# Inverse roots of two layer norms: a power and one Newton step on GpSimd instead of a bit seed on VectorE and three Newton steps

## The diff under test

Both norms' variances, seeds and inverse roots are now made by GpSimd. The variance is raised to the power -0.5 by a `pow` with a tile of exponents, and one Newton step follows. VectorE's `ln_seed` and its two calls are gone; GpSimd itself waits for the squares (and, for the second norm, for the gate parts of the tile before, which are GpSimd's own). The semaphore of the chain counts 7 steps instead of 16. The group norm of layer 0 keeps its seed and Newton steps on VectorE.

```diff
-    RSQRT_STEPS = 16
+    RSQRT_STEPS = 7
...
+        exponent = sb("exponent", [P, 4])
...
+            nc.gpsimd.memset(exponent[:, :], -0.5)
             nc.gpsimd.memset(halves[:, :], 1.5).then_inc(consts_made, 1)
...
             def ln_rsqrt(k, m):
+
+                pool.wait_ge(squared[k], m + 1)
+                if k == 1 and m:
+                    pool.wait_ge(parted, m)
+                step, base = rsqrt_step[k], RSQRT_STEPS * m
+                var, square, half, scale = (rsm[k][:, i, :] for i in range(4))
+                nc.gpsimd.tensor_scalar(var, tsq[k][:, :], 1.0 / C, LN_EPS, ALU.mult, ALU.add).then_inc(step, 1)
+                pool.wait_ge(step, base + 1)
+                nc.gpsimd.tensor_tensor(scale, var, exponent[:, :], ALU.pow).then_inc(step, 1)
+                nc.gpsimd.tensor_scalar(half, var, -0.5, None, ALU.mult).then_inc(step, 1)
+                pool.wait_ge(step, base + 3)
+                nc.gpsimd.tensor_tensor(square, scale, scale, ALU.mult).then_inc(step, 1)
+                pool.wait_ge(step, base + 4)
+                nc.gpsimd.tensor_tensor(square, square, half, ALU.mult).then_inc(step, 1)
+                pool.wait_ge(step, base + 5)
+                nc.gpsimd.tensor_tensor(square, square, halves[:, :], ALU.add).then_inc(step, 1)
+                pool.wait_ge(step, base + 6)
+                nc.gpsimd.tensor_tensor(scale, scale, square, ALU.mult).then_inc(step, 1)
                 s = [rsm[k][:, i, :] for i in range(4)]
-                assert rsqrt_newton(nc.gpsimd, s, rsqrt_step[k], RSQRT_STEPS * m, 4, halves[:, :]) == RSQRT_STEPS
...
-            def ln_seed(k, m):
-                dve.wait_ge(squared[k], m + 1)
-                if k == 1 and m:
-                    dve.wait_ge(parted, m)
-                s = [rsm[k][:, i, :] for i in range(4)]
-                v.tensor_scalar(s[0], tsq[k][:, :], 1.0 / C, LN_EPS, ALU.mult, ALU.add).then_inc(rsqrt_step[k], 1)
-                dve.wait_ge(rsqrt_step[k], RSQRT_STEPS * m + 1)
-                rsqrt_seed(v, s, rsqrt_step[k], RSQRT_STEPS * m, 1)
...
-                    if j == 3:
-                        ln_seed(0, n - 1)
...
-                    if j == 5:
-                        ln_seed(1, n - 3)
```

## The computation

```python
def _ln_t(v, eps=1e-5):
    m = jnp.mean(v, axis=-1, keepdims=True)
    s = jnp.var(v, axis=-1, keepdims=True)
    return (v - m) / jnp.sqrt(s + eps)

x = _L0_conv_ref(x, ...)          # group norm, softmax attention over 4096 tokens, x + o
t = _to_tokens(x)
t = t + _L1_attn_ref(_ln_t(t), Wq, bq, Wk, bk, Wv, bv)
t = t + _L1_ffn_ref(_ln_t(t), router_w, router_b, expert_w, expert_b)   # top 2 of 8 experts
x = _from_tokens(t, x)
```

## Where the time went without the edit

| | before |
|---|---|
| median of 3 runs | 2132.92 us (2131.34 to 2133.2) |
| profiled execution | 2130.34 us, span 2128.4 us, mean granted clock 0.99 |
| PE waits for GpSimd gate parts (L1068) | 15.2 us, 4 times, longest 6.7 |
| PE waits for the scaled first norm (L1012 <- ACT L509) | 12.8 us, 4 times |
| PE waits for exponentials (L962, L978 <- ACT L463) | 16.3 us |

### Profiler output for the unedited kernel

One profiled execution on the slowest core, in us unless ns is written; L12 is line 12 of the kernel. 1 busy time (PEld: TensorE's weight loads), 2 busy tenths in 40 slices (PEclk: granted clock), 3 DMA queues, 4 the chain that ended last, 5 costly groups with the idle time before them and its releaser, 6 DMA issues.

```text
span 2128.4 us, 34945 instructions
## 1 busy us (share of the span) xinstructions
PE 2008.4 (94%) x11815; PEld 1280.3 (60%) x11903; DVE 1804.1 (85%) x3204; ACT 1593.0 (75%) x3122; POOL 584.2 (27%) x1704
## 2 busy tenths in 40 slices
PE   4889999999999999999999999999999999999976
PEld 1555666655666666665666666666566666666642
DVE  4887898898898888898888998989889888889834
ACT  3887787778787778888678887877778777888720
POOL 0011132332223232332223332233223233223332
PEclk9999999999999999999999999999999999999997
DMA  2798887776788778887677888887768887778810
GB/s 69 143 174 160 155 161 154 148 140 124 140 154 147 150 153 154 150 157 136 124 138 150 157 154 160 155 147 139 122 128 154 149 150 141 152 150 152 161 23 15
DMA packets 1083173, 297.47 MB, mean 140 GB/s; under 512 B 1068156, under 2 KB 1070684, under 8 KB 1082996
## 3 DMA queue, kind: packets, MB, share of 16 engines
q1 hardware_dynamic: 1081268, 294.78, 74.1%
q10 hardware_dynamic: 1728, 0.46, 0.1%
HBM read 18.35 MB, written 8.39 MB: 13 GB/s over the span
## 4 chain that ended last, share of the span: by engine, by line
PE 47%; ACT 18%; DVE 17%; issue 12%; POOL 5%; DMA 1%; ACTq 0%; SPq 0%; DVEq 0%; POOLq 0%
PE psS L978 14%; DVE probs L724 7%; PE ps L1083 6%; ACT split L474 6%; ACT probs L463 5%; PE psO L996 5%; PE psO L998 5%; PE psO L997 5%; DVE split L734 3%; PE ps L1034 3%; PE ps L1024 2%; ACT xt L491 2%; ACT y L501 2%; POOL rsm L308 1%; DVE zg L832 1%
## 5 line engine op out<-in xcount | busy, mean ns | idle before, releaser
L463 ACT ACTIVATE probs<-psS,nb,sc 128x1024 f32<-128x1024 f32 x512 | 614.4, 1200 | 242.2 <-DVE probs L724 241.5
L734 DVE SCALAR_TENSOR_TENSOR split<-probs,weight,split 128x1024 f16<-128x1024 f32 x512 | 675.3, 1319 | 95.2 <-ACT split L474 88.6
L724 DVE TENSOR_SCALAR_CACHE_REDUCE probs<-psS,nsc 128x1024 bf16<-128x1024 f32 x512 | 655.0, 1279 | 79.1 <-PE psS L978 71.8
L474 ACT ACTIVATE split<-probs,weight 128x1024 f16<-128x1024 f32 x512 | 587.0, 1146 | 87.8 <-POOL weight L339 86.7
L996 PE MATMUL psO<-turned_p,vh 128*128 128x256 f16 x2048 | 559.1, 273 | 0.7 <-DMA turned_p<-split 0.6
L997 PE MATMUL psO<-turned_p,vh 128*128 128x256 f16 x2048 | 558.8, 273 | 0.0
L998 PE MATMUL psO<-turned_p,vl 128*128 128x256 f16 x2048 | 558.8, 273 | 0.0
L978 PE MATMUL psS<-kh,qh 128*128 128x512 f16 x1024 | 305.7, 380 | 11.6 <-ACT probs L463 7.3
L978 PE MATMUL psS<-kh,ql 128*128 128x512 f16 x1024 | 305.5, 380 | 0.0
L978 PE MATMUL psS<-kl,qh 128*128 128x512 f16 x1024 | 305.5, 380 | 0.0
L1083 PE MATMUL ps<-zg,ew_s 128*128 128x512 f32 x512 | 267.0, 604 | 11.5 <-DVE zg L832 9.1
(11 more groups left out here) (175 smaller groups left out, 2329.5 us busy)
## 6 DMA issues: line engine op xcount, KB each, us to landing
h<-x_in SPq DMA_DIRECT2D x32, 256.0 KB, 4.2
turned_p<-split SPq DMA_TRANSPOSE x512, 4.3
tt<-x_in SPq DMA_DIRECT2D x32, 256.0 KB, 3.7
out<-ob SPq DMA_DIRECT2D x32, 256.0 KB, 3.0
ew_s<-expert_w SPq DMA_DIRECT2D x1, 512.0 KB
wkv_s<-l_wkvT SPq DMA_DIRECT2D x1, 128.0 KB
bkv_s<-l_bkv_rows SPq DMA_DIRECT2D x1, 128.0 KB
turned_p<-c_sel SPq DMA_DIRECT2D x1, 96.0 KB
```

Of the source, the lines that this page charges most:

```text
L463: nc.scalar.activation(probs[:, k % RP, :], bank("scores", k), ACT.Exp, scale=sc[:, :], bias=nb[:, t % 2, g:g + 1], accum_out=rowsum[:, t ...
L474: nc.scalar.activation(split[:, k % RH, 0, :], probs[:, k % RP, :], ACT.Copy, scale=weight[:, t % 2, g:g + 1]).then_inc(high_split, 1)
L724: v.tensor_scalar(probs[:, k % RP, 0:KG // 2].bitcast(bf16), bank("scores", k), nsc[:, :], None, ALU.mult, ALU.min, accum_out=nb[:, t % 2, ...
L734: v.scalar_tensor_tensor(split[:, k % RH, 1, :], probs[:, k % RP, :], weight[:, t % 2, g:g + 1], split[:, k % RH, 0, :], ALU.mult, ALU.sub ...
```

## Timing with the edit

The kernel now needs 0.84% less time.

| | before | after |
|---|---|---|
| median of 4 runs | 2132.53 us (2131.34 to 2133.2) | 2114.5 us (2113.49 to 2115.37) |
| ratio after/before, 95% interval | | 0.9916, 0.9904 to 0.9929 |
| profiled execution | 2130.34 us, span 2128.4 | 2114.52 us, span 2112.6 |

What follows compares the result with a forecast made beforehand. The prediction took TensorE to bound the kernel, with about 60 us of steady waits; perhaps a twentieth, 3 us, comes back and the tail gives nothing, so 2132.9 - 3 = 2130 us, range 2120 to 2140.

Steps and rivals of the forecast that it cites:

- TensorE sets the pace, and other engines count only where it waits: Steady stretch: TensorE busy 2008.4 of 2128.4 us; savings on other engines count only in its waits, about 60 us.
- The weight comes 1.3 to 2.4 us earlier: GpSimd's softmax weight, behind the norm's chain and the offset, comes 1.3 to 2.4 us earlier with the shorter chain.
- Most of it vanishes as slack: ScalarE's high split saves at most 64 us of weight waits; five slots and six buffers before TensorE absorb most.
- VectorE's relief: Four small VectorE operations per norm, 64 times, are removed: about 0.16 to 0.17 us each, near 42 us busy time.
- The tail gives nothing: In the tail no gain: the gate's first VectorE operation waits for TensorE's router product rather than the norm.
- The rival, a slow power at 3 us or more that makes the kernel slower: GpSimd's power emulated in software: 64 x 3 us more, TensorE sees some 10 us, giving 2143 us; slower: chance 0.18.

## Review

### Why the time fell by 18 us, and why the prediction missed it

**The main cause.** GpSimd's chain of small operations for the first norm stands ahead of the softmax weight in GpSimd's queue, and the change made this chain shorter. In a tile in the middle of the kernel the weight came 11.84 us earlier in the trace than before the change, while the matrix product of an expert in the same slot, which waited for nothing, came only 11.28 us earlier: the shorter chain brought the weight 0.56 us forward. The weight is waited for by ScalarE's high split, and that by VectorE's low split; behind it in VectorE's queue stand the statistics of the next image and then `zg`, the input of the next expert product. Before the change TensorE waited for this `zg` once a tile, in 17 of the tiles 5 to 23. Counted from one expert product to the next this cost 0.49 us of a 60.36 us tile, and it accounts for 8.3 of the 15.8 us between the two profiled executions. In the first tiles, which have no experts yet, the same shorter chain cut TensorE's wait for the norm itself from 3.78 to 2.72 us. With two extra steps of 0.28 us in this chain alone the tile took 60.36 us again and the kernel 2126.85 us instead of 2114.5. With VectorE's four operations put back and the chain left short, the kernel still took 2118.6 us. With the second norm alone changed it took 2131.36, as before (ratio 0.9997, 0.9988 to 1.0006).

**"TensorE sets the pace, and other engines count only where it waits": right.** In the tiles of images 1 to 3 the gain sits where a wait of TensorE went away. The last image, where VectorE has no statistics of a next image to take, has no such wait and gained 0.2 us in seven tiles. The room was somewhat smaller than the prediction's 120 us of idle time: the trace of before lacks the records of 88 matmuls, and with them TensorE is busy some 8 us longer.

**"The weight comes 1.3 to 2.4 us earlier": right in kind, over-sized.** In that tile it was 0.56 us. The power costs 1.04 us, inside the assumed 0.2 to 2 us but well over the 0.2 us of a multiply, on which the shorter chain was sized. And one step of the new chain is stretched, as one of the old was:

```profile
1253.87 1.28 DVE L753 SCALAR_TENSOR_TENSOR split<-probs,weight,split 128x1024 f16<-128x1024 f32 x1 [0.64 <-ACT split L493]
1253.93 1.27 POOL L360 TENSOR_TENSOR rsm<-rsm 128x4 f32<-128x4 f32 x1
```

A multiply of 0.20 us started 0.06 us into VectorE's low split and ended with it. In the 51 cases where one of the two operations behind the power took over 1.05 us, it ended within 0.1 us of the end of VectorE's low split, which reads two SBUF tensors. The Trainium skill's "GPSIMD Engine Reference", section "Key points", states that GpSimd shares its SBUF interfaces with VectorE and contends with instructions that have two SBUF inputs; the trace agrees, with those 51 cases.

**"Most of it vanishes as slack": the step that failed.** The prediction followed the weight along the data, to the transposed probabilities, where it counted on five slots of delay and six buffers; in both traces no product with the values waits there from the first of these chains on. It did not follow it along VectorE's queue, where the late low split holds up an expert input that has no slack. Hence it put the return at a twentieth of TensorE's waits, 3 us, where 18 us came back. The cue was in the page of before, in the row of the expert product; its last figures are TensorE's idle time before it and who ended it:

```profile
L1083 PE MATMUL ps<-zg,ew_s 128*128 128x512 f32 x512 | 267.0, 604 | 11.5 <-DVE zg L832 9.1
```

The 9.1 us are 17 pieces of 0.53 or 0.54 us, each with a gate matmul in it whose record is missing; from start to start each cost 0.49 us. With the statistics put behind `zg` in the kernel before, and nothing else touched, the kernel took 2123.92 us beside 2131.83: that one wait was worth 8 us.

**VectorE's relief: counted, but not placed.** 42 us of its operations went, and its busy time fell by 24.4 us. On time they paid about 3 us: 4 by the medians of the kernels with and without VectorE's operations put back, 2.6 by their profiled executions. It lies at the image ends, where TensorE waits for VectorE's channel statistics (0.60 us before, at most 0.15 after) and for its low half of the keys (0.34 us before, none after). The intervals of the two kernels' ratios (0.9922 to 0.9955 and 0.9904 to 0.9929) touch, so the size is known to a few us only; the waits themselves are seen.

**The first tiles, left out of the sum.** The norm's wait stood in the table, 12.8 us in four pieces. Three of them, 10.5 us, lie in tiles 2 to 4 and fell to 8.1 us; the fourth lies in the last tile and fell from 2.28 to 2.22. The tiles 0 to 4 gave 3.0 us, known to about 1 us.

**"The tail gives nothing": open.** Last tile and tail gave 1.4 us in the profiled executions. They were 2.0 us shorter than before with VectorE's operations put back as well, so it is not VectorE's relief; with the second norm alone changed they were 1.5 us longer. Each figure is from one execution, and what moved them was not isolated.

**The rival, a slow power at 3 us or more that makes the kernel slower: did not happen.** The power was measured at 1.04 us. That a longer chain costs time was sound, as the two extra steps showed, and its price was far too low: 0.56 us more chain cost 12 us, where the prediction allowed 10 us for a weight 2 us later.

### What to carry to other kernels

Follow a wait along each engine's queue as well as along the data: whatever stands behind the waiting instruction is late too, and one of those may feed the bottleneck with no slack. Sum the bottleneck's waits by their size and count; many waits of the same 0.5 us, one in each period, are one fixable spot, whatever the busy shares say. Measure what such a wait costs from start to start of the bottleneck's own work, since a missing record makes the idle time look longer. And before a chain is moved out of the way of one reader, look how much slack its other reader has: with the unshortened chain moved one slot later, behind the weight, a tile gained 0.5 us and gave 0.3 back, and the kernel as a whole took 2135.54 us beside 2132.33.

### What the hardware showed that was not expected

- A power over 128x4 fp32 values takes 1.04 us on GpSimd, steadily (1035 to 1046 ns in 64), against 0.198 us for a multiply of the same shape. So in a tile in the middle of the kernel seven operations, in place of VectorE's seed and twelve steps of 0.28 us, brought the weight only 0.56 us forward.
- In the kernel before, all 61 operations of GpSimd's chains that started while VectorE's 1.28 us split of two SBUF inputs ran took 1.1 to 1.3 us instead of 0.2 and ended with it. The 70 that had started before the split did took their usual 0.2 us. After the change 52 of them were stretched. So nearly every one of the 64 chains, long or short, holds one such step, and a chain's length is not the sum of its steps.
- The schedule repeats to 0.01 us: the idle time before the expert product was 0.53 or 0.54 us in each of 17 tiles, and with the chain lengthened the products of a tile stood 4.16 us apart again, against 4.17 before and 3.68 after.
